# Two chunks of gate and up in one step of a fused attention and expert kernel

**Profiler page.** How to read it: one execution, slowest core, us unless ns; L and a number is a source line. 1 busy time by engine, 2 the same in 40 slices (tenths; PEclk the granted TensorE clock), 3 DMA queues, 4 the chain that set the end, 5 groups by cost and what they waited for, 6 DMA issues and landing times.

```text
span 748.3 us, 13221 instructions
## 1 busy us (share of the span) xinstructions
PE 675.1 (90%) x4818; PEld 312.3 (42%) x4818; DVE 447.8 (60%) x1233; ACT 545.5 (73%) x670; POOL 273.6 (37%) x544
## 2 busy tenths in 40 slices
PE   3699889999499999989999999998999999999971
PEld 1344222233145555444555555544555555532220
DVE  7854543452047587766665758676666566723756
ACT  4657697988558877666777888675777778889960
POOL 2306177767401642453612173354361226240000
PEclk9779998999879999999999999999999999999995
DMA  4366103153621423243182143324327223125100
GB/s 127 113 212 235 57 1 110 50 182 106 204 82 45 138 72 124 87 143 123 54 273 87 53 138 96 107 80 157 115 87 243 87 59 128 38 100 210 57 1 28
DMA packets 34559, 82.48 MB, mean 110 GB/s; under 512 B 5916, under 2 KB 11171, under 8 KB 34496
## 3 DMA queue, kind: packets, MB, share of 16 engines
q1 hardware_dynamic: 29376, 72.67, 29.5%
q0 software_dynamic: 4544, 8.44, 3.3%
q10 hardware_dynamic: 576, 0.53, 0.3%
HBM read 49.16 MB, written 33.36 MB: 110 GB/s over the span
## 4 chain that ended last, share of the span: by engine, by line
PE 64%; POOL 14%; DVE 10%; issue 5%; ACT 4%; DMA 2%; SPq 0%; POOLq 0%; DVEq 0%
PE ps L1335 23%; PE ps L1353 12%; PE ps L1324 12%; POOL expert_in L465 8%; PE ps L1297 7%; PE ps L1232 5%; ACT ex L598 3%; PE ps L1272 2%; POOL rtmp_pool L258 2%; DMA expert_in<-xn_rows,slot 1%; POOL rtmp_pool L259 1%; PE ps L1310 1%; PE ps L1259 1%; DVE qkT L733 1%; DVE qkT L735 1%
## 5 line engine op out<-in xcount | busy, mean ns | idle before, releaser
L598 ACT ACTIVATE ex<-ps 128x1024 f32<-128x1024 f32 x512 | 493.6, 1022 | 167.2 <-PE ps L1324 163.9
L1335 PE MATMUL ps<-ex,vaug 128*9 128x512 f32 x2048 | 274.9, 609 | 4.1 <-DVE osb L1031 3.5
L1324 PE MATMUL ps<-qst,kst 32*128 32x512 f32 x1024 | 168.2, 506 | 15.1 <-ACT ex L598 12.1
L1324 PEld LDWEIGHTS ps<-qst,kst 32*128 32x128 f32 x1024 | 67.8, 185 | 247.0 <-ACT ex L598 227.3
L485 POOL DMA_INDIRECT expert_out<-ys_s,y_at x78 | 81.1, 1040 | 185.7 <-DVE ys_s L753 167.9
L1353 PE MATMUL ps<-xs_hi,w_hi 128*128 128x256 f32 (+1 forms) x234 | 77.4, 331 | 1.6 <-DVE hT L1049 1.6
L465 POOL DMA_INDIRECT expert_in<-xn_rows,slot x64 | 62.8, 982 | 19.8 <-issue 19.5
L1353 PE MATMUL ps<-xs_hi,w_lo 128*128 128x256 f32 (+1 forms) x234 | 66.1, 283 | 0.0
L1353 PE MATMUL ps<-xs_lo,w_hi 128*128 128x256 f32 (+1 forms) x234 | 65.9, 282 | 0.0
L1297 PE MATMUL ps<-w_ex,hT 128*128 128x128 f32 (+1 forms) x468 | 62.6, 283 | 0.0
L1046 DVE SCALAR_TENSOR_TENSOR ga<-th,ps 128x256 f32<-128x256 f32 (+1 forms) x117 | 48.4, 414 | 18.8 <-ACT th L608 18.6
(11 more groups left out here) (221 smaller groups left out, 607.2 us busy)
## 6 DMA issues: line engine op xcount, KB each, us to landing
w_ex<-wpack SPq DMA_DIRECT2D x39, 544.0 KB, 3.6
parts<-qkT SPq DMA_DIRECT2D x64, 256.0 KB
kst<-parts SPq DMA_DIRECT2D x12, 512.0 KB, 5.0
qst<-parts SPq DMA_DIRECT2D x12, 512.0 KB, 6.2
xs_s<-expert_in SPq DMA_DIRECT2D x39, 129.0 KB, 3.8
expert_in<-w_ex SPq DMA_DIRECT2D x9, 512.0 KB, 9.0
xn_rows<-expert_out SPq DMA_DIRECT2D x4, 512.0 KB, 6.9
v_all<-expert_out SPq DMA_DIRECT2D x4, 512.0 KB, 7.8
```

The costliest lines, as they stand in the source:

```text
L598: A(ex[:, st % 2, 2 * hp:2 * hp + 2, :], ps[:, 2 * hp:2 * hp + 2, :], ACT.Exp, scale=DH ** -0.5, bias=SHIFT).then_inc(s["exp_done"], 1)
L1324: last = M(ps[:, h, :], kst[n % 2][rows, kb * P:(kb + 1) * P], qst[n % 2][rows, qh * QH:(qh + 1) * QH], start=True, stop=True)
L1335: last = M(bank(O_BANK)[32 * h:32 * h + VA, :], vaug[:, n // GB % 2, kb, at:at + VA], ex[:, st % 2, h, :], start=(kb == 0), stop=(kb == JT ...
```

**Starting point.**

- time, median of 3 runs: 746.86 us (746.24 to 750.92)
- profiled execution: 750.38 us, span 748.3 us
- TensorE (PE): 675.1 us busy, 90% of the span
- ScalarE (ACT): 545.5 us busy, 73%
- VectorE (DVE): 447.8 us busy, 60%
- GpSimd (POOL): 273.6 us busy, 37%
- matmul busy in 300 to 400 / 400 to 500 us: 96.20 / 99.18 us

**Task.**

```python
xn = _layernorm(x)                                   # x: (4, 1024, 128) f32
# attention branch
v = _log_map(mu, xn)
q, k = proj_h(v @ Wq.T), proj_h(v @ Wk.T)            # clipped, first channel a time coordinate
sc = (-einsum('bhqi,bhki->bhqk', q[..., :1], k[..., :1])
      + einsum('bhqc,bhkc->bhqk', q[..., 1:], k[..., 1:])) / dh ** 0.5
at = softmax(sc)
out = einsum('bhqk,bhkc->bhqc', at, vv)
attn = _project(_exp_map(mu, out @ Wo.T))
# expert branch
topw, topi = top_k(softmax(xf @ w_router.T), 2)
gate = silu(einsum('th,eih->eti', xf, w_gate))       # I = 352 hidden
up = einsum('th,eih->eti', xf, w_up)
down = einsum('eti,ehi->eth', gate * up, w_down)
x = x + attn + ffn
```

**Change tried.** The first two chunks of a tile stand together in step x + 2, the third in step x + 4, and step x + 3 has no chunk; before, they stood in x + 2, x + 3 and x + 4. VectorE splits the weights in steps x, x + 1 and x + 3 instead of the step ahead of each chunk. The transposes of the sums move one step later within the expert phase (into the step without a chunk), and the output projections' transposes one or two steps.

```diff
-GU_AT = {x + 2 + c: 3 * k + c for k, x in enumerate(X_AT) for c in range(3)}
+
+GU_AT = {x + 2 + c: (3 * k, 3 * k + 1, 3 * k + 2)[c:c + 2 if c == 0 else c + 1] for k, x in enumerate(X_AT) for c in (0, 2)}
+SPLIT_AT = {x + (0, 1, 3)[c]: 3 * k + c for k, x in enumerate(X_AT) for c in range(3)}
...
-    chains = [[(JT * c + (12 if FFN0 < JT * c + 12 < Y_AT[-1] else 10), "o", (c,)) for c in range(2 * NG - 1)]]
+    chains = [[(JT * c + (13 if FFN0 < JT * c + 13 < Y_AT[-1] else 10), "o", (c,)) for c in range(2 * NG - 1)]]
...
-        at = BSTEPS * (hb // 2) + (61, 69)[hb % 2] if hb < NHB - 2 else 251
+        at = BSTEPS * (hb // 2) + (62, 71)[hb % 2] if hb < NHB - 2 else 251
         chains += [[(at, "aT", (hb,)), (at + 2, "proj", (hb,))]]
...
-                if st in GU_AT:
-                    n = GU_AT[st]
+                for n in GU_AT.get(st, ()):
                     m = IC[n % 3][1]
                     act.wait_ge(s["gu_psum"], n + 1)
...
-                if st + 1 in GU_AT:
-                    split_weights(GU_AT[st + 1])
+                if st in SPLIT_AT:
+                    split_weights(SPLIT_AT[st])
                     slices -= 1
-                if st - 1 in GU_AT:
-                    gate(GU_AT[st - 1])
+                for n in GU_AT.get(st - 1, ()):
+                    gate(n)
+                slices += 1 - len(GU_AT.get(st - 1, (0,)))
                 slices -= reads(st, MID)
...
-                if st in GU_AT:
-                    gate_up(GU_AT[st])
+                for n in GU_AT.get(st, ()):
+                    gate_up(n)
```

**Forecast.** TensorE was taken to bound the kernel where the change acts; losses of 13 us (tiles without a turn) and 5 us (with one), less about 8 us hidden in empty steps, gave net +10 us: 756.5 us, range 747 to 767.

**After the run.** Change in run time: +2.2%.

| | before | after |
|---|---|---|
| time, median | 748.84 us (746.24 to 754.64, 6 runs) | 764.84 us (762.65 to 771.17, 6 runs) |
| profiled execution | 750.38 us, span 748.3 us | 770.74 us, span 769.0 us |

The ratio is 1.0222, 95% interval 1.0175 to 1.027. The change makes the kernel 16 us slower.

What follows compares the result with a forecast made beforehand.

Steps and rivals of the forecast that it cites:

- its direction: Whole kernel: slower, net +10 us; slower by over 1% given 0.61, within 1% 0.27, faster by over 1% 0.12.
- The chain in the empty step: Step x + 3, without a chunk: exponentials let the third chunk start only 2.96 us in; double step to y 8.04 us.
- The turn of the sums: In 20 tiles: its cost hides in the empty step, so such a tile loses 0.24 us, 5 us in all.
- The loss per tile: Double step to y step: 0.70 us in 19 tiles without a turn (13 us), 0.24 us in 20 with one (5 us).
- The part given back: Empty steps: other uses of the lent bank hide there, at 0.5 to 1.1 us each, about 8 us back.
- the eleven uses of the bank: Some eleven other lent-bank uses counted as falling into empty steps, hidden at 0.5 to 1.1 us each.
- The step that failed: Four steps of a tile: total work stays the same, only its spread changes; net +10 us.
- The other side: Empty step's exponentials keep up; only the 0.20 us wait goes, 39 times: 739 us; faster by over 1% given 0.12.

**Why the prediction was right in its direction and too small.**

**The main cause.** The change cost 16 us (748.84 to 764.84 us), and two of its parts carry that. The step without a chunk (x + 3), behind the double step (x + 2), is no longer covered by TensorE's work and waits for its own exponentials: with the three chunks of a tile in three steps again and all else as changed, the expert phase from step 68 to step 224 took 450.6 us, not 460.3, so that 9.7 of the 15.8 us lost there are the double step's. What stayed, 6.2 us with a spell of lower clock of some 1.6 us in it, goes with the weight splits that were moved ahead to make the double step possible: with the splits also back in the step ahead of each chunk, the phase took 441.0 us, below the 444.5 us of before. The splits thus cost 6 to 8 us with the chunks apart: 1.6 us of the 9.7 us between these two runs is that spell, which only the first had, and up to 1.8 us lie in the first four steps. With the splits back, the turns of the sums and the output projections, left where the change puts them, give back 1 to 3.5 us. The parts do not simply add up: with the chunks apart, the splits still early and the turns of the sums put back instead, the phase took 446.0 us, so the early splits and the moved output projections together added only 1.5 us there. The second part rests on the phase of one execution each; by the whole time, the kernel with the chunks apart is not told apart from the kernel before (753.29 us, ratio 1.0032, interval 0.9994 to 1.0071).

**The chain in the empty step: right.** The prediction said that the third chunk could start only 2.96 us after the empty step begins, and that double step to y step would take 8.04 us. The trace after has 2.96 and 8.05 us. With half of the second exponential instruction left out in these steps, and nothing else changed, the third chunk started 2.54 us after, tiles without other uses of the bank went from 11.0 to 10.58 us, and the kernel took 752.73 us: the exponentials, not VectorE's two gates, end the step. The turn of the sums is hidden there as said: the step takes the same with it and without.

**The loss per tile: right. The part given back: right in its sum, in part by luck.** The prediction charged 0.70 us to each of 19 tiles without a turn and 0.24 us to each of 20 with one, 18 us, took off 8 us for other uses that hide in empty steps, and came to +10 us. Against the kernel that differs only in the chunks, the tiles lost 0.68 us (10.32 to 11.00) and 0.24 us (10.77 to 11.01), 17.7 us in all, and the phase 9.7 us: 8.0 us came back. But these are not the eleven uses of the bank that the prediction counted. Tile by tile, with the spells of lower clock taken off, seven of the eleven gave back some 0.4 to 1.0 us each, about 5 us in all, and the four projections of the next batch in steps 113 and 177 gave nothing (the tiles lost 0.7 us with them too). The other 3 us came back in the first tile of the phase and in two tiles without such a use, so the agreement of the sum is partly luck.

**The step that failed: what else the change moves was priced at nothing.** The prediction said that the total work stays and only its spread over the four steps of a tile changes, and set +10 us as the whole effect; measured were +16 us. The earlier splits had no term in the sum, and 6.2 us of the 15.8 us stayed when the double step was taken out. The splits move no TensorE work, but VectorE works in order, and what stands ahead in its queue holds what TensorE waits for. In step x the split stands ahead of the reading of x from the lent bank, and y needs that bank. Where the tile's loads were still under way, VectorE idled 1.77 us for the DMA there and y waited 0.45 us; where GpSimd squared the projections of the next batch, the split took 2.01 us, not 0.28, and y waited 1.72 us. The kernel with the chunks together has that slow split as well, at the same two places, with waits of 0.9 us behind them; whether its splits can stand later was not tried, so the size of this term is known only for the kernel with the chunks apart. Held splits are not new with the change: the kernel before has two of 1.98 us, elsewhere, and its gate and up matmuls wait 0.82 us behind each.

**Four projections in two steps.** The prediction counted projections of the next batch as hidden wherever they fell in an empty step. Four of them in a row, in a double step and the empty one behind it, were not: the fourth waited 1.37 us for VectorE to empty the bank, and the four steps took 15.90 us, not 12.23. The empty step is the smaller part of that: with the chunks apart and the projections in the same places the four steps still took 15.19 us, and with the splits back too 13.40 us. Putting the transposes of v one place earlier, to spread them, did not help: 14.28 us there, but a wait of 1.30 us for VectorE's scaling ahead of it, and 764.41 us in all.

**The other side.** The case that the exponentials of the empty step keep up, and the time falls to 739 us, did not occur in any tile without other uses: there the third chunk waits the full 2.96 us.

**What to carry to other kernels.**

Where one engine may run only one step behind another, spread the filler evenly: a step without filler still lasts as long as the chain that the filler hid (here 2.96 us to the third chunk), and the long step beside it does not make up for it. When a change moves an instruction on an engine that is far from busy, ask what stands behind it in that engine's queue and which data it waits for at its new place; here two splits of about 0.7 us in a tile, one step earlier, cost 6 to 8 us. Undo the parts of a change one at a time and also together, since one part's cost can depend on where another stands; and compare the stretch that they touch, with the granted clock of each trace over it, since the lower clock in the first 60 us put step 12 back by 6 us.

**What the runs showed of the hardware.**

A VectorE cast from SBUF to SBUF that starts 0.03 us after a GpSimd tensor_tensor is held until that one ends: 2.01 us, not 0.28, ending 0.15 us after the 1.89 us squares. It is held and not slowed in general: a VectorE operation with one input in PSUM took its usual 0.41 us beside the same squares. The Trainium skill, "SBUF — State Buffer", section "SBUF: two separate sides", says that VectorE and GpSimd share a port pair under an exclusive lock, held for the whole instruction, against VectorE operations in a two-port mode or (where the GpSimd operation reads SBUF) with two SBUF inputs, and that the other side fully blocks; the trace agrees, as the cast ends just behind the squares, though no run here shows the cast's mode.

A cast that starts first is not always served first. In the kernel with the chunks apart, a cast that takes 0.25 us elsewhere started while GpSimd worked on an indirect DMA, 0.51 us ahead of the squares, and still took 2.56 us and ended 0.13 us after them:

```profile
300.56 0.98 POOL L487 DMA_INDIRECT expert_out<-ys_s,y_at  x1 [0.30 <-issue]
...
301.04 2.56 DVE L1038 CAST w_hi<-w_ex 128x192 fp32r<-128x192 f32 x1
...
301.55 1.92 POOL L422 TENSOR_TENSOR sq<-qk 128x1024 f32<-128x1024 f32 x1
```

Between steps 72 and 224 the granted clock fell to 0.50, the 1.2 GHz level, in two of the traces, right after a wait of TensorE. With the chunks apart it fell after a wait of 1.73 us (0.83 over 530 to 540 us), and the 12 y matmuls took 2.85 us instead of 1.60; a wait of 1.72 us at the same point one batch earlier was followed by no fall (1.00 over 336 to 352 us). In the changed kernel it fell after a wait of 1.66 us (0.83 over 335 to 345 us), and the same wait one batch later was followed by none (1.00 over 530 to 540 us).
